# Softmax sums from the exponentials' high and low parts, and half of the low parts made on GpSimd

## The diff under test

The pair sum and its two parts go. TensorE takes the sums from `w_hi` and `w_lo` of both halves, with 16 matmuls a unit in place of 8. VectorE makes `w_lo` of the first half of the keys alone; GpSimd makes that of the second half. ScalarE no longer rounds the pair sum.

```diff
@@ TensorE
-                        pe.wait_ge(pair_hi_ready, u - 2)
-                        pe.wait_ge(pair_lo_ready, u - 2)
+                        i = (hp + 1) % 2
+                        pe.wait_ge(w_hi_ready, u - 2)
+                        pe.wait_ge(w_lo_ready, u - 2)
+                        pe.wait_ge(w_rest_ready, u - 2)
+                        terms = [w[:, i, j, :] for w in (w_hi, w_lo) for j in range(TT)]
                         for c in range(QT):
-                            for w in (pair_hi, pair_lo):
+                            for n, w in enumerate(terms):
                                 last = nc.tensor.matmul(sum_rows, pick_row[:, c, :], w[:, c * P:(c + 1) * P],
-                                                        start=(c == 0 and w is pair_hi), stop=(c == QT - 1 and w is pair_lo))
+                                                        start=(c == 0 and n == 0), stop=(c == QT - 1 and n == len(terms) - 1))
                         last.then_inc(sums_done, 1)
-                        pe.wait_ge(w_lo_ready, u - 2)
-                        pe.wait_ge(w_hi_ready, u - 2)
@@ ScalarE
-                            act.wait_ge(pair_ready, u - 2)
+                            act.wait_ge(w_rest_ready, u - 2)
                         nc.scalar.activation(w_f[:, :, :], ps_s[:, :, :], ACT.Exp).then_inc(w_ready, 1)
...
-                        act.wait_ge(pair_ready, u - 1)
-                        if live(b, hp, 3):
-                            act.wait_ge(sums_done, u - 2)
-                        nc.scalar.activation(pair_hi[:, :], pair_f[:, :], ACT.Copy).then_inc(pair_hi_ready, 1)
@@ VectorE
-                        nc.vector.tensor_tensor(w_lo[:, i, :, :], w_f[:, :, :], w_hi[:, i, :, :].bitcast(F32), ALU.subtract).then_inc(w_lo_ready, 1)
+                        nc.vector.tensor_tensor(w_lo[:, i, 0, :], w_f[:, 0, :], w_hi[:, i, 0, :].bitcast(F32), ALU.subtract).then_inc(w_lo_ready, 1)
@@ GpSimd
-                        pool.wait_ge(w_ready, u - 1)
-                        if live(b, hp, 3):
-                            pool.wait_ge(pair_hi_ready, u - 2)
-                            pool.wait_ge(pair_lo_ready, u - 2)
-                        nc.gpsimd.tensor_tensor(pair_f[:, :], w_f[:, 0, :], w_f[:, 1, :], ALU.add).then_inc(pair_ready, 1)
                     if mixed(b, hp, 0):
                         fetch(b, hp, 0)
                     if live(b, hp, 2):
-                        pool.wait_ge(pair_hi_ready, u - 1)
-                        nc.gpsimd.tensor_tensor(pair_lo[:, :], pair_f[:, :], pair_hi[:, :].bitcast(F32), ALU.subtract).then_inc(pair_lo_ready, 1)
+                        pool.wait_ge(w_hi_ready, u - 1)
+                        i = hp % 2
+                        nc.gpsimd.tensor_tensor(w_lo[:, i, 1, :], w_f[:, 1, :], w_hi[:, i, 1, :].bitcast(F32), ALU.subtract).then_inc(w_rest_ready, 1)
```

More of the change, by code:

```diff
@@ L854, in build @@
         w_lo_ready = sem("w_lo_ready")
-        pair_ready = sem("pair_ready")
-        pair_hi_ready = sem("pair_hi_ready")
-        pair_lo_ready = sem("pair_lo_ready")
+        w_rest_ready = sem("w_rest_ready")
         av_done = sem("av_done")
@@ L906, in build @@
         w_lo = sbuf(work, "w_lo", [P, 2, TT, PAIR], F32R)
-        pair_f = sbuf(work, "pair_f", [P, PAIR])
-        pair_hi = sbuf(work, "pair_hi", [P, PAIR], F32R)
-        pair_lo = sbuf(work, "pair_lo", [P, PAIR], F32R)
         rec_rows = sbuf(work, "rec_rows", [QT, 2, P])
@@ L1106, in step @@
                             pe.wait_ge(otf_ready, u - 4)
-                        i = (hp + 1) % 2
                         for j in range(TT):
@@ L1221, in step @@
                         nc.scalar.activation(ot_hi[:, hp % 2, :], ot_f[:, :], ACT.Copy).then_inc(ot_hi_ready, 1)
-                    if live(b, hp, 2):
-                        act.wait_ge(pair_ready, u - 1)
-                        if live(b, hp, 3):
-                            act.wait_ge(sums_done, u - 2)
-                        nc.scalar.activation(pair_hi[:, :], pair_f[:, :], ACT.Copy).then_inc(pair_hi_ready, 1)
                     if hp == 0 and started(b):
```

## The computation

```python
q = l2norm((xn @ Wq) * 16) * 4          # per head, 256 x 128
k = l2norm(xn @ Wk) * 4                 # shared by the heads
sim = einsum('bhid,bjd->bhij', q, k)
attn = softmax(sim, axis=-1)
out = einsum('bhij,bjd->bhid', attn, v) # then @ Wout and a layer norm
return x + layernorm(out @ Wout) * silu(ffn(xn))
```

## Where the time went without the edit

| | |
|---|---|
| profiled execution, its time | 907.7 us |
| its span | 905.9 us |
| TensorE matmul (PE), busy | 725.2 us, 80% |
| VectorE (DVE), busy | 688.0 us, 76% |
| ScalarE (ACT), busy | 452.5 us, 50% |
| GpSimd (POOL), busy | 501.2 us, 55% |
| `w_lo` on DVE, L1323, 128x1024 | 64 times, 1320 ns mean |
| `pair_f` on POOL, L1378, 128x512 | 64 times, 1298 ns mean |

### Profiler output for the unedited kernel

The page is one execution under the profiler, slowest core; times in us unless marked ns, Lnnn a source line. Parts: engine busy times, 40 slices in busy tenths (PEclk is TensorE's granted clock), DMA queues, the critical chain, the costliest instruction groups (busy, mean ns, idle before and its releaser), DMA issues. The chain is left out here.

```text
span 905.9 us, 16839 instructions
## 1 busy us (share of the span) xinstructions
PE 725.2 (80%) x5094; PEld 634.9 (70%) x5095; DVE 688.0 (76%) x1284; ACT 452.5 (50%) x1152; POOL 501.2 (55%) x425
## 2 busy tenths in 40 slices
PE   2700349999997976768988888988899999999994
PEld 2600239989997965756777776876688888888873
DVE  5089956656665533449999999999989889798895
ACT  1400034434433322246666666666677677776761
POOL 1106056555555432058888977977756566555651
PEclk9855569999999989879999999999999999999997
DMA  6100049899999999412213222222112111111211
GB/s 225 59 0 0 0 142 285 268 285 282 297 285 225 191 206 181 146 29 71 64 61 81 66 77 76 62 78 73 49 48 59 42 55 35 47 47 41 48 52 59
DMA packets 68047, 99.65 MB, mean 110 GB/s; under 512 B 9473, under 2 KB 51457, under 8 KB 67873
## 3 DMA queue, kind: packets, MB, share of 16 engines
q1 hardware_dynamic: 39344, 56.51, 20.6%
q0 software_dynamic: 9216, 25.18, 12.7%
q10 hardware_dynamic: 19440, 17.41, 5.6%
HBM read 77.96 MB, written 21.10 MB: 109 GB/s over the span
## 5 line engine op out<-in xcount | busy, mean ns | idle before, releaser
L767 POOL DMA_INDIRECT x_in<-xn_rows,token_of x128 | 121.3, 948 | 140.3 <-PE ps_x L679 85.8
L1383 POOL TENSOR_TENSOR pair_lo<-pair_f,pair_hi 128x512 fp32r<-128x512 f32 x64 | 91.1, 1423 | 81.4 <-ACT pair_hi L1227 81.0
L806 DVE TENSOR_TENSOR he<-ps_gu,gate_e 64x256 f32<-64x256 f32 x128 | 54.7, 427 | 102.9 <-ACT gate_e L745 101.4
L1367 POOL DMA_INDIRECT sh_raw<-slot_y,slots x64 | 88.8, 1387 | 46.0 <-POOLq L608 34.7
L1197 ACT ACTIVATE w_f<-ps_s 128x1024 f32<-128x1024 f32 x64 | 65.7, 1026 | 81.1 <-PE ps_s L1057 81.1
L1330 DVE TENSOR_TENSOR ot_lo<-ot_f,ot_hi 128x512 fp32r<-128x512 f32 x64 | 97.1, 1516 | 1.4 <-ACT ot_hi L1221 1.4
L692 PE MATMUL ps_gu<-xe,we 128*128 128x128 f32 x512 | 71.6, 285 | 23.8 <-issue 18.8
L1378 POOL TENSOR_TENSOR pair_f<-w_f 128x512 f32<-128x512 f32 x64 | 83.1, 1298 | 13.7 <-ACT w_f L1197 12.2
L1396 POOL TENSOR_TENSOR q_scale<-q_var,minus_half 128x4 f32<-128x4 f32 x64 | 73.4, 1147 | 28.0 <-DVE q_var L1342 26.8
L1323 DVE TENSOR_TENSOR w_lo<-w_f,w_hi 128x1024 fp32r<-128x1024 f32 x64 | 84.5, 1320 | 1.5 <-ACT w_hi L1205 1.4
L692 PEld LDWEIGHTS ps_gu<-xe,we 128*128 128x128 f32 x512 | 64.9, 199 | 26.3 <-issue 21.8
(11 more groups left out here) (217 smaller groups left out, 2249.2 us busy)
## 6 DMA issues: line engine op xcount, KB each, us to landing
we<-w_expert SPq DMA_DIRECT2D x128, 192.0 KB, 4.4
slot_y<-y_out ACTq DMA_DIRECT2D x64, 256.0 KB, 5.3
rec_b<-rec_line SPq DMA_DIRECT2D x64, 256.0 KB, 3.3
wa_raw<-w_attn SPq DMA_DIRECT2D x16, 272.0 KB, 5.5
x_sb<-x SPq DMA_DIRECT2D x8, 256.0 KB, 5.4
xn_rows<-x_sb SPq DMA_DIRECT2D x2, 1024.0 KB, 4.6
x_in<-xn_rows,token_of POOLq DMA_INDIRECT x128
x_back<-x SPq DMA_DIRECT2D x8, 256.0 KB, 3.8
```

Source lines behind the costliest of these rows:

```text
L767: nc.gpsimd.indirect_dma_start(x_in[:, i, k, :], None, xn_rows, bass.IndirectOffsetOnAxis(token_of[:, 2 * d + k:2 * d + k + 1], 0)).then_i ...
L1367: nc.gpsimd.indirect_dma_start(picks[:, i, k, :], None, slot_y, bass.IndirectOffsetOnAxis(slots[:, at, k:k + 1], 0)).then_inc(picked_in[i] ...
L1383: nc.gpsimd.tensor_tensor(pair_lo[:, :], pair_f[:, :], pair_hi[:, :].bitcast(F32), ALU.subtract).then_inc(pair_lo_ready, 1)
```

## Forecast, written ahead of the run

TensorE was taken to bound the attention alone, VectorE to be the fuller engine in the mixed part. The terms +9, -5 and -1 summed to about +3 us, so 911 us, range 899 to 921.

## On the chip

Change in run time: -2.6%.

The changed kernel takes 883.11 us, median of four runs (880.21 to 890.24), against 908.74 us before (902.02 to 909.28): ratio 0.9744, 95% interval 0.970 to 0.979. The profiled execution took 882.7 us with a span of 880.9 us.

The account below looks back on a forecast made before the run.

Parts of the forecast that it names:

- the mechanism: Mixed part: ot_lo falls from 1.62 to about 0.7 us, free of GpSimd's pair_lo; q_norm comes about 1 us sooner.
- the price of the sums: TensorE, every unit: eight more sum matmuls, 0.06 us apart, cost about 0.47 us a unit.
- the term of the mixed part, -5 us: Mixed part: VectorE's relief ends most TensorE waits, against 19 us of new sums; -5 us, between -10 and +5.
- the waits of 20.1 us: Mixed part: TensorE's waits for q_norm, most of which should go, with a few more behind the key transposes.
- the idle time of 32 us in the busy table: Mixed part: TensorE is busy for 267.88 of 300 us; the prediction called the rest 32 us of idle time.
- the prediction's strongest rival: Mixed part: TensorE's 32 us idle go nearly whole, giving -13; with the last part at +8, about 902 us.
- where the mixed part ends: The prediction began the attention alone at about 720 us, with 40 units charged to the mixed part before it.
- the last part, +9 us: Attention alone, last 24 units: 11 us of new sums on TensorE, less 1 to 3 from idle time.
- the drain behind the last unit: Pipeline's end: removing the pair sum, on no path that ends last in the steady state, gives only about 1 us.

## Review

### Why the prediction was wrong: the idle time of TensorE in the mixed part was undersized

- **The main cause.** The change made the kernel 2.6% faster (908.74 to 883.11 us) because GpSimd no longer makes `pair_lo` while VectorE makes `ot_lo`, the low part of the attention's output ahead of its projection. With `pair_lo` alone taken away from the kernel before, and as many matmuls, it took 863.93 us against 905.31. With a fill of equal length in its place, which reads nothing, it took 874.51 (two executions of each): about 31 us are the hold on VectorE's subtractions, `ot_lo` above all, and about 10 come with any operation of that length there (GpSimd's time, and small copies of VectorE that the fill holds too; these were not taken apart). The 16 sums then give back 28 to 29 us (854.0 us with 8 of them).
- **Right: the mechanism.** The prediction said that `ot_lo` would fall to about 0.7 us because GpSimd's subtraction moves away from it, and that `q_norm`, the scaled queries that TensorE transposes, would then come sooner. In the mixed part, where VectorE and GpSimd also combine the experts' results, `ot_lo` went from 1535 to 713 ns, and TensorE's wait for `q_norm`, 20.1 us, is gone. That GpSimd's remaining subtraction might stretch the halved `w_lo` instead, as the prediction added, came true in 11 of 59 meetings; in the others GpSimd waited, or the two hardly met.
- **Right: the price of the sums.** 0.47 us a unit was forecast from two starts 0.06 us apart; the kernels with 16 and 8 sums differ by 0.44 to 0.45 us a unit.
- **Wrong: the term of the mixed part, -5 us.** It came out at -27.1 us. The prediction took the waits of 20.1 us and the idle time of 32 us in the busy table as what there was to win. In the late part of the changed kernel with 8 sums, TensorE is busy for 99% and a batch takes 54.84 us; this is called its own pace here. Three mixed batches of the kernel before took 197.84 us, so 33.3 us of them were idle. The changed kernel took 178.54 us for them, 2.2 us above three batches at its own pace with 16 sums (58.79 us each). The 33.3 us, less 2.2 that stayed and 11.85 of new sums, are the 19.3 us won in these three; the first mixed batch won the other 7.8. Nearly all the idle time went, not most of a smaller number, and even the prediction's strongest rival, that the 32 us go nearly whole, gave 902 us. The busy time of TensorE understates idle time, since rows are longer than the distance between starts (0.28 us against 0.12 for the matmuls of the output projection) and reach into the waits: in two mixed batches the table has 15.6 us idle (131.40 less 115.81), where the pace says 21.7 (131.34 less 2 x 54.84). The Trainium skill, "Trainium Kernel Development and Optimization", Performance Expectations, calls matmul busy time a bad metric of how close a kernel is to its limit, and the busy share of LDWEIGHTS, the weight loads, one of the good ones. This trace agrees: before, matmuls were busy for 88% of two mixed batches and weight loads for 74.5%, against 88.5% where TensorE is full; that is 84% of full, and the pace says 83.5%.
- **Wrong: where the mixed part ends.** The prediction charged 40 mixed units with 19 us of sums and read the mixed part from 420 to 720 us. The starts of the exponentials show 32 units and a step at 662 us, so the sums of the mixed part are 32 x 0.49, 16 us, and the stretch that was read took in a whole late batch, in which there is less to win (2.7 us against some 11 in each mixed one).
- **Wrong in size: the last part, +9 us.** The last three batches, which this term meant, lost 3.4 us, and all from the fifth batch on 4.6. The idle time there, which was to take back 1 to 3 us in all, was 2.7 us a batch (57.56 less 54.84), and it took back that much of the 3.95 us of sums in each batch. The hold was at work there too: a late batch of the kernel before took 57.56 us, and 55.35 without `pair_lo` or with the fill in its place.
- **The rule behind the hold.** The Trainium skill, "SBUF — State Buffer", Who interferes with whom, says that a DVE instruction with two SBUF inputs contends with a GpSimd instruction that reads SBUF, not with one that only writes it. The trace agrees: 43 of 62 `ot_lo` ended 0.53 to 0.61 us after the `pair_lo` that they met, and beside the fill each took at most 0.69 us. The same section of the Trainium skill says that issue order decides who blocks. The rows can neither confirm nor refute this, since their starts do not show that order. In the kernel before all 28 `ot_lo` that started behind `pair_lo` were held, but so were 17 that started 0.32 to 0.34 us ahead. In the changed kernel, 39 of VectorE's `w_lo` started 0.08 to 0.20 us behind GpSimd's and took 0.67 to 0.69 us while GpSimd's took 1.90 to 2.03; the nine that started 0.47 us or more behind took 0.83 to 1.73. No run changed the order alone.
- **What did not matter.** Handing half of `w_lo` to GpSimd: with all of it on VectorE the kernel took 881.91 us. The removal of `pair_f` and `pair_hi` and the sharing of `w_lo` make up, together, the 10 us between 863.93 us (the kernel before without `pair_lo`) and 854.0 us (the changed kernel with 8 sums); they were not taken apart. In the drain behind the last unit 0.8 us were won, where about 1 was forecast.

### What to carry to other kernels

Where GpSimd works beside VectorE, look for VectorE rows that last longer than rows of the same size with an operand in PSUM, and compare their ends with the ends of GpSimd's rows: what looks like a busy VectorE may be one that is held, and one GpSimd instruction taken away or moved can win back more than VectorE's own work. What an engine can win is measured against its pace where it is full, unit by unit from the starts of one instruction that occurs once in each; the busy share of a pipelined engine hides part of its idle time, and stretches must end where the stages end.

### What the runs showed of the hardware that was not expected

- In the kernel with a fill in the place of `pair_lo`, the small copy `gate_now` (128x4, one operand in SBUF), which took 158 ns in the median in the kernel before, took 1.07 us when it met the fill: it started at 526.23 and ended at 527.30, and the fill ended at 527.28. All eight `gate_now` that met a fill ended 0.02 to 0.03 us after it. So a fill, which does not hold VectorE's subtraction, does hold its copy. The Trainium skill, "SBUF — State Buffer", Who interferes with whom, names copies among the operations that can enter a two-port mode and then contend with GpSimd; no run here shows which mode this copy ran in.
- When GpSimd and VectorE subtract side by side, either can be the one that waits: `ot_lo` took 2.19 us in the kernel before, and in the changed kernel GpSimd's `w_lo` took 2.02 us beside an undisturbed 0.67 us of VectorE's `w_lo` (with no such operation of VectorE beside it, it takes 1.26 to 1.29 us).
